# Query block of a decoder layer: eight staging places, first queries on the scalar engine's queue, second mask half and values behind the query stores

### What is the reference?

```python
def reference(x, ctx, mask, ...):
    x = x + self_attention(layernorm(x))
    x = x + cross_attention(layernorm(x), ctx, mask)     # the change is at its start
    return x + feed_forward(layernorm(x))

def cross_attention(x, cond, mask):
    q = w8a8_linear(x, wq, bq).reshape(B, N, 16, 32).transpose(0, 2, 1, 3)
    k = (cond @ wk.T + bk) ...                           # same heads
    v = (cond @ wv.T + bv) ...
    scores = einsum('bhnd,bhld->bhnl', q, k) / sqrt(32) + mask
    o = einsum('bhnl,bhld->bhnd', softmax(scores), v)
    return w8a8_linear(o, wo, bo)

def w8a8_linear(x, w, b):
    qx, sx = quantise_rows(x)                            # x / sx rounded to -127..127
    qw, sw = quantise_rows(w)
    return (qx @ qw.T) * (sx * sw) + b
```

### What was edited?

The four-place ring becomes eight places, one for each query tile: four in `xprobsT` as before, four in a new buffer that lasts as long as the query block. The wait of `high` on the stores is gone. The loads of the first queries move from the sync queue to the scalar engine's queue, behind its fourth high part and its eighth evacuation. The second mask half and the first values are asked for after all stores instead of before them. In cross attention the vector engine waits once more for all stores, before it writes the second score buffer.

```diff
-    RING = 4
...
-        t1 = k.sb("scaled_queries", [P, RING, 512], F32, c)
-        staging = t0.PT[:, :, :, :].rearrange("p a b c -> p (a b c)").bitcast(F32R)
-        qst = [staging.rearrange("p (s i c) -> p s i c", s=2, i=RING)[:, part] for part in range(2)]
+        t1 = k.sb("scaled_queries", [P, 4, 512], F32, c)
+        staging = [t0.PT[:, :, :, :].rearrange("p a b c -> p (a b c)").bitcast(F32R).rearrange("p (s i c) -> p s i c", s=2,
+                                                                                               i=4),
+                   k.sb("late_queries", [P, 2, 4, 512], F32R, c)]
+
+        def qst(part, i):
+            return staging[i // 4][:, part, i % 4, :]
...
             t0.load_mask(sp, 0, 0)
-            t0.load_mask(sp, 0, 1)
-            t0.load_values(sp, 0, 0)
             for i, (b, oc) in enumerate(queries):
                 sp.wait_ge(s["lo"], i + 1)
                 for part in range(2):
                     heads = qd[2 * b + oc // 2, part, 4 * (oc % 2):4 * (oc % 2) + 4]
-                    sp.dma_start(heads.rearrange("h d t -> (h d) t"), f32(qst[part][:, i % RING, :]))\
-                        .then_inc(stored[i % RING], 16)
-                if i == 1:
-                    sp.wait_ge(stored[0], 2 * 16)
-                    t0.load_queries(sp, 0, 0)
+                    sp.dma_start(heads.rearrange("h d t -> (h d) t"), f32(qst(part, i))).then_inc(stored[i % 4], 16)
+            t0.load_mask(sp, 0, 1)
+            t0.load_values(sp, 0, 0)
...
             def high(i):
                 b, oc = queries[i]
                 act.wait_ge(s["free32"], turn_of["q", oc, b] + 1)
-                if i >= RING:
-                    act.wait_ge(stored[i % RING], i // RING * 2 * 16)
...
             for i in range(KC):
                 high(i)
                 evacuate(TB + i)
+            act.wait_ge(stored[0], 2 * 16)
+            t0.load_queries(act, 0, 0)
             for i in range(KC, NQ):
                 high(i)
...
                 if i == 0 and (v := earlier(turn, PER, (u - 1) * LB)) is not None:
                     dve.wait_ge(s["tr_v"], v)
+                if isinstance(turn[0], int) and group(turn) == 0 and u == 1 and i == 0:
+                    for stored in t0.stored:
+                        dve.wait_ge(stored, t0.all_stored)
```

More of the change, by code:

```diff
@@ L1158, in high @@
                 act.wait_ge(s["free32"], turn_of["q", oc, b] + 1)
-                if i >= RING:
-                    act.wait_ge(stored[i % RING], i // RING * 2 * 16)
-                nc.scalar.activation(qst[0][:, i % RING, :], t1[:, i % RING, :], ACT.Identity,
+                nc.scalar.activation(qst(0, i), t1[:, i % 4, :], ACT.Identity,
                                      bias=bqx[:, oc:oc + 1]).then_inc(s["hi"], 1)
@@ L1202, in scaled @@
                     dve.wait_ge(s["free32"], turn_of["sx", b, 0] + 1)
-                if i >= RING:
-                    dve.wait_ge(s["lo"], i - RING + 1)
-                nc.vector.scalar_tensor_tensor(t1[:, i % RING, :], b32[turn % 4][:, :], sw[:, oc:oc + 1],
+                if i >= 4:
+                    dve.wait_ge(s["lo"], i - 3)
+                nc.vector.scalar_tensor_tensor(t1[:, i % 4, :], b32[turn % 4][:, :], sw[:, oc:oc + 1],
                                                sxb[:, b * T:b * T + T], ALU.mult, ALU.mult).then_inc(s["free32"], 1)
@@ L1210, in low @@
                 dve.wait_ge(s["hi"], i + 1)
-                nc.vector.scalar_tensor_tensor(qst[1][:, i % RING, :], t1[:, i % RING, :], bqx[:, oc:oc + 1],
-                                               f32(qst[0][:, i % RING, :]), ALU.add, ALU.subtract).then_inc(s["lo"], 1)
+                nc.vector.scalar_tensor_tensor(qst(1, i), t1[:, i % 4, :], bqx[:, oc:oc + 1],
+                                               f32(qst(0, i)), ALU.add, ALU.subtract).then_inc(s["lo"], 1)
             chain.step(nc.vector.memset(minus_round[:, :], -ROUND))
```

### Where does the old version spend its time?

The page is one execution under the profiler, slowest core; times in us unless marked ns, Lnnn a source line. Parts: engine busy times, 40 slices in busy tenths (PEclk is TensorE's granted clock), DMA queues, the critical chain, the costliest instruction groups (busy, mean ns, idle before and its releaser), DMA issues. The chain is left out here.

```text
span 1027.9 us, 17035 instructions
## 1 busy us (share of the span) xinstructions
PE 917.6 (89%) x5600; PEld 675.4 (66%) x5614; DVE 710.3 (69%) x1606; ACT 585.5 (57%) x1187; POOL 313.1 (30%) x227
## 2 busy tenths in 40 slices
PE   6987876798999899989998539999999999968898
PEld 5865665686888788878877425666666666633444
DVE  3422663677776777767675658888888889656894
ACT  3337141455454444635452438887888888657774
POOL 0113000000000000000000208888988989336750
PEclk9999888999999999999999878999999999989999
DMA  5899642102100200101000599787598651058001
GB/s 177 277 386 331 192 113 82 42 1 62 32 1 1 71 20 0 37 24 31 0 11 1 143 309 233 196 192 181 180 263 183 167 163 53 1 117 171 1 11 72
DMA packets 94292, 116.36 MB, mean 113 GB/s; under 512 B 32672, under 2 KB 61984, under 8 KB 94112
## 3 DMA queue, kind: packets, MB, share of 16 engines
q1 hardware_dynamic: 85216, 83.72, 30.1%
q0 software_dynamic: 9024, 31.99, 9.7%
HBM read 83.18 MB, written 26.21 MB: 106 GB/s over the span
## 5 line engine op out<-in xcount | busy, mean ns | idle before, releaser
L1552 DVE CUSTOM_DVE_ANT_0 xprobs<-xscore,mask_half 128x1024 f32<-128x1024 f32 x128 | 155.3, 1215 | 3.6 <-PE xscore L1406 3.6
L1142 POOL TENSOR_SCALAR norm<-norm,row_inv_scale 128x512 f32<-128x512 f32 x8 | 5.4, 696 | 484.2 <-DVE row_inv_scale L1189 484.2
L1489 ACT ACTIVATE xprobs<-xprobs,xneg_max 128x1024 f32<-128x1024 f32 x128 | 146.2, 1143 | 3.0 <-DVE xneg_max L1552 3.0
L1419 PE MATMUL xtrans<-identity,xprobs 128*128 128x128 f32 x1024 | 135.2, 275 | 3.3 <-ACT xprobs L1489 1.1
L1419 PEld LDWEIGHTS xtrans<-identity,xprobs 128*128 128x128 f32 x1024 | 118.1, 141 | 25.2 <-ACT xprobs L1489 7.6
L808 ACT ACTIVATE probsT_hi<-trans_bank 128x128 fp32r<-128x128 f32 (+3 forms) x128 | 55.3, 432 | 134.0 <-PE trans_bank L726 74.8
L1563 DVE COPY xprobsT<-xtrans 128x512 f32<-128x512 f32 x128 | 88.4, 690 | 41.8 <-issue 23.1
L1406 PE MATMUL xscore<-packed_k,packed_q 128*128 128x512 f32 x256 | 97.9, 467 | 14.5 <-PEq L1043 13.3
L1500 ACT ACTIVATE xprobsT<-xtrans 128x512 f32<-128x512 f32 x128 | 76.5, 597 | 58.7 <-PE xtrans L1419 57.1
L798 ACT ACTIVATE probs<-probs,neg_max 128x512 f32<-128x512 f32 (+3 forms) x128 | 71.9, 562 | 44.4 <-DVE neg_max L895 41.6
L1352 POOL TENSOR_SCALAR ffn_weight_rows<-ffn_weight_rows 128x1024 f32<-128x1024 f32 x24 | 87.4, 3644 | 2.2
(11 more groups left out here) (245 smaller groups left out, 2159.0 us busy)
## 6 DMA issues: line engine op xcount, KB each, us to landing
packed_k<-keys_split SPq DMA_DIRECT2D x32, 512.0 KB, 12.9
packed_q<-queries_split SPq DMA_DIRECT2D x32, 256.0 KB, 6.1
keys_split<-key_hi SPq DMA_DIRECT2D x16, 256.0 KB, 4.6
keys_split<-key_lo SPq DMA_DIRECT2D x16, 256.0 KB, 5.2
ctx_rows<-in_wg POOLq DMA_DIRECT2D x8, 512.0 KB, 9.1
ctx_rows<-in_wu POOLq DMA_DIRECT2D x8, 512.0 KB, 7.9
values_scratch<-value_out SPq DMA_DIRECT2D x16, 256.0 KB, 2.3
ctx_rows<-in_wd POOLq DMA_DIRECT2D x8, 512.0 KB, 7.5
```

The source lines that it names most:

```text
L1419: last = nc.tensor.transpose(p_t[hp][:, h2, t * P:t * P + P], S[u % 2][:, (2 * hp + h2) * HT + t, lb * P:lb * P + P], k.ident[:, :])
L1489: nc.scalar.activation(sl, sl, ACT.Exp, bias=nmax[:, u % 2, i:i + 1], scale=-1.0, accum_out=den[:, u % 2, i:i + 1]).then_inc(s["exp"], 1)
L1552: nc.vector.tensor_tensor_reduce(S[u % 2][:, i, :], p_s[i % 2][:, :], mask[UNITS[u][1]][:, i % HT, :], -1.0, BIG, ALU.add, ALU.min, nmax[: ...
```

### How long did it take before?

| what | before |
|---|---|
| time, median of 3 | 1031.14 us (1029.35 to 1032.35) |
| profiled execution: its time, its span | 1029.93 us, 1027.9 us |
| mean granted TensorE clock | 0.963 |
| TensorE busy | 917.6 us, 89% |
| VectorE busy | 710.3 us, 69% |
| ScalarE busy | 585.5 us, 57% |
| GpSimd busy | 313.1 us, 30% |
| DMA read and written | 83.18 MB, 26.21 MB |
| mean DMA rate, 555 to 640 us | 199 GB/s |

### Faster or slower?

About level: a run takes 0.44% less time than it did.

| what | before | after |
|---|---|---|
| time, median of 6 runs each | 1030.45 us (1029.35 to 1032.35) | 1025.94 us (1025.06 to 1027.39) |
| ratio, 95% interval | | 0.9956 [0.9937, 0.9975] |
| profiled execution: its time, its span | 1029.93 us, 1027.9 us | 1027.39 us, 1025.3 us |
| mean granted TensorE clock | 0.963 | 0.960 |
| TensorE, VectorE, ScalarE busy | 917.6, 710.3, 585.5 us | 920.1, 710.0, 584.9 us |

The kernel is 4.5 us faster, 0.44%, with an interval from 0.25% to 0.63%. The engines are about as busy as before (within 2.5 us): time was taken out of a wait. The profiled executions enter the query block at times up to 5 us apart, from stages that the change does not touch, so distances are counted from the start of the first scaled tile (587.60 us before, 588.84 after).

What follows compares the result with a forecast made beforehand. It took late query stores, queued behind mask, values and the sync queue's stop, to hold up cross attention; starting 6.6 us earlier, less 0.6 us given back, gave 1031.1 - 6.0 = 1025.1 us, range 1021.5 to 1029.8.

Steps and rivals of the forecast that it cites:

- The lateness of the stores: Query block: stores are late behind 2 MB of mask and the values, and the sync queue stops for the first store.
- with eight places the ring wait goes: Query block: eight staging places remove the scalar engine's four waits for stores, 11.9 us in all.
- The compute term: Query block: fifth tile scaled at 595.04, four more at two 0.75 us operations each, one to drain, ending about 601.8.
- the term for the block's end: Query block's end: mask half and values issued behind the last stores, 1 us more; cross attention near 604.3, not 610.91.
- The giveback: Cross attention: nearly saturated transfers, second keys needed for the seventeenth score tile some 6 us earlier; 0.6 us taken off.
- The forecast way to no gain: Cross attention: second mask half, a 16.0 us load, landing 7 us later than 619, stalls the second unit 10 us; 1035 us.

### Why was the prediction right, and where it missed?

The prediction was 1025.1 us with a range of 1021.5 to 1029.8; the kernel took 1025.94 us against 1030.45 before (ratio 0.9956, interval 0.9937 to 0.9975). The gain was forecast at 6.0 us and measured at 4.5. The forecast started from a time before of 1031.1 us, 0.7 more than the median of six runs, and by that luck the time is off by 0.8 us only. Distances below are counted in the profiled executions, from the first tile that the vector engine scales in the query block; the score tiles are the first work of cross attention behind it.

**The main cause: the sync queue stopped for the first query store, and the stores of the later tiles stood behind that stop.** Before, the first queries were asked for 11.30 us after the first scaled tile, when the first store had landed; the third tile, ready at 593.21, was stored at 600.69, after a stop of 4.8 us. With nothing changed but the load of the first queries moved to the scalar engine's queue, the kernel took 0.9962 of the time before (interval 0.9950 to 0.9975), as good as the whole change within its interval. In the traces this move alone brought the first score tile 2.81 us earlier of the whole change's 4.78, and the last operation 3.43 us of 3.80; 0.3 us of the latter came between the first and the twelfth score tile (16.75 us, 17.05 before) and not in the query block. With that load left on the sync queue, but eight places and the mask half and values behind the stores, the stop lasted 0.8 us, ended after 6.27 us, and the ratio was 0.9958 (0.9943 to 0.9972): a short stop shows no cost. The Trainium skill, "DMA: Bandwidth & Descriptors", section "Anatomy of one DMA — SWDGE (gpsimd) path", says that a semaphore wait takes place on the issuing sequencer before dispatch, and that the DMA engines only consume their queues. The trace agrees for the sync queue: the rate of transfers fell to 44 GB/s from 598.2 to 598.8, just before the stop ended, while stores that were ready had not been asked for.

**The lateness of the stores was read rightly.** The prediction named both reasons, the loads ahead in the queue and the stop. With the mask half and values behind the stores the first store was there 6.27 us after the first scaled tile, and 11.30 before. But it entered the move of the first queries and the new place of the mask half and values as costs of about 1 us each, and not as what earns the gain.

**The step "with eight places the ring wait goes" gave the gain to the wrong part.** Before, the scalar engine waited 11.9 us for places in the ring of four. This wait did go, but the places earned little of the gain. Eight places alone gave a ratio of 0.9986 (0.9972 to 1.0001); the last operation of the trace came 2.1 us earlier, of which about 0.3 us come from where the count starts in that trace. With the whole change but the old ring of four, one ring wait of 3.6 us was left, and 3.6 us of the whole change's 3.8 us at the last operation remained (ratio 0.9974, 0.9957 to 0.9992). So most of the ring wait was a symptom: with the first queries' load moved and nothing else, no high part waited for its place any more beyond the scalar engine's own stop for the first store.

**The compute term held, the term for the block's end was too small.** From the fifth scaled tile to the end of the last low part the prediction added up 6.75 us, and 1 us for the scalar engine's own stop for the first store. The trace has 7.16 us in all, and 6.25 with the first queries back on the sync queue beside the other two parts, so the stop cost 0.9 us. What failed is the step from there to the first score tile. The prediction gave 1 us to the mask half and values and 0.5 us, with no reason, to everything else; before, with no such loads, this stretch took 1.44 us (609.47 to 610.91). The trace has 3.98: the last two stores were issued only at 604.01, 0.62 us after the last low part was ready, took 1.34 us, the mask half and values held the sync queue for another 1.39 us, and the first score tile came 0.59 us later. So cross attention starts 4.78 us earlier, not 6.6.

**The giveback was real and larger than the 0.6 us taken off, but only a part of it is the second keys.** Of 4.78 us at the first score tile 4.20 are left at the seventeenth and 3.80 at the last operation. The seventeenth now waits 0.28 us for the second keys, for which the prediction took off 0.6; another 0.21 us went between the first and the twelfth score tile (17.26 us, 17.05 before). The last of these keys was asked for 4.1 us sooner than before and landed 1.0 us sooner: 21.4 us after its issue, 18.3 before. With the mask half and values issued in the next block, the start was 7.57 us earlier, but the seventeenth tile waited 2.51 us for these keys and 4.12 us were left at the end. That limits what a still earlier start can bring: from 605 to 630 us the transfer engines are busy throughout (a share of 1.05 to 1.07, where about 1 is full), and the second keys land between 626 and 635 us.

**The forecast way to no gain did not happen.** The prediction feared that the second mask half would land 16.0 us or more after its issue and stall the second unit. It landed 7.3 us after its issue, at about 612.7, ahead of the second unit's first score tile at 617.64. The 16.0 us was the median of two loads asked for together right behind the first keys (14.3 and 17.7 us).

**What stays open.** The 3.8 us between the two traces lie within the interval of the measured gain, 2.6 to 6.5 us (0.0025 and 0.0063 of 1030.45 us). Where the 0.4 us between the seventeenth tile and the end went is open, and so is why TensorE came back to its full clock at different times after the idle gap. The mask half and values behind the stores, with nothing else changed, were not tried. The variants with most of the change lie too close in time for their intervals to rank them.

### What carries over to other kernels?

A wait placed in a queue of issues delays everything behind it in program order, not only the load that needs it: look in the trace for work that was ready and not asked for (here a store ready at 593.21 and issued at 600.69), and put the load that waits on an engine whose next work needs that wait anyway. Before enlarging a ring, ask why its places come free late. And before counting an earlier start as gained, find the next load that everything must wait for: here the second keys took 2.5 us back when the start of cross attention was moved up furthest, by 7.57 us.

### What did the runs show of the hardware?

While packed loads moved, the rate was half of what it was with others, though the transfer engines were as busy. The stretches of the kernel after (us; busy time of TensorE, its weight loads, VectorE, ScalarE and GpSimd, with counts; granted TensorE clock; DMA share; GB/s): in the first the mask half, the values and stores move; in the second mostly keys and queries for 32 partitions a load, going by when they were issued and landed.

```profile
605.00:610.00 5.00, 2.05 (x4) 1.17 (x5) 1.29 (x3) 1.30 (x2) 1.64 (x4) 0.50 1.05 408
...
620.00:630.00 10.00, 9.95 (x71) 7.48 (x71) 7.38 (x14) 6.91 (x13) 9.41 (x6) 0.82 1.06 212
```

The DMA share is 1.05 and 1.06, the rate 408 and 212 GB/s. So a full DMA share does not say how many bytes move, and the second keys, which set the start of the seventeenth score tile, are among the slow loads; no run tried why the packed loads are slow.

Moving a load to another engine's queue did not make the transfers faster: the four loads of the first queries took 1.80 us to issue and 4.9 us (median) to land on the scalar engine's queue, 1.74 and 4.4 us on the sync queue before. The Trainium skill, "DMA: Bandwidth & Descriptors", section "Issuing engines are not separate DMA queues", says that issuing from several engines saves only the sequencer's time to initiate a DMA, usually little beside the DMA itself. In this trace the saved sequencer time is mostly a stop and not the issue: of the 7.48 us that the third tile's stores stood (593.21 to 600.69), 4.85 were the stop, 1.74 the issue of the four loads, and 0.84 the issue of the second tile's stores.
